# Moving small ScalarE and VectorE steps to other slots in a windowed graph-attention kernel

**Profile.** How to read it: one execution, slowest core, us unless ns; L and a number is a source line. 1 busy time by engine, 2 the same in 40 slices (tenths; PEclk the granted TensorE clock), 3 DMA queues, 4 the chain that set the end, 5 groups by cost and what they waited for, 6 DMA issues and landing times.

```text
span 2521.9 us, 61235 instructions
## 1 busy us (share of the span) xinstructions
PE 2320.3 (92%) x17807; PEld 1784.8 (71%) x17807; DVE 2125.9 (84%) x5603; ACT 2049.1 (81%) x3408; POOL 1723.1 (68%) x1829
## 2 busy tenths in 40 slices
PE   3997899999999999999999999999999999999997
PEld 2775677777777777777777777777777777777775
DVE  4786699888888888888888888888888888888887
ACT  1343989888888888888888889888888888888894
POOL 3566777776777767767776677677667776777770
PEclk8998999999999999999999999999999999999999
DMA  6886444444344444434444444344444444444440
GB/s 182 280 297 227 125 129 131 130 126 118 113 127 117 118 117 127 116 116 120 125 117 114 118 124 122 115 118 123 119 118 118 125 118 116 121 124 118 129 116 24
DMA packets 167573, 330.18 MB, mean 131 GB/s; under 512 B 46331, under 2 KB 92001, under 8 KB 167378
## 3 DMA queue, kind: packets, MB, share of 16 engines
q0 software_dynamic: 90208, 252.28, 34.1%
q1 hardware_dynamic: 77202, 76.35, 10.1%
HBM read 273.42 MB, written 56.64 MB: 131 GB/s over the span
## 4 chain that ended last, share of the span: by engine, by line
PE 30%; DVE 25%; ACT 23%; issue 18%; DMA 2%; DVEq 1%; POOL 0%; SPq 0%; POOLq 0%; ACTq 0%
PE pm L952 9%; ACT e_buf L776 8%; DVE s_buf L1182 5%; ACT e_buf L753 5%; ACT e_buf L786 5%; DVE h_buf L1113 4%; DVE e_buf L1140 4%; PE z_ps L893 4%; PE z_ps L890 3%; DVE sel L1168 3%; PE z_ps L850 3%; PE pm L926 3%; PE pm L905 3%; ACT selT L772 2%; DVE yx L1156 1%
## 5 line engine op out<-in xcount | busy, mean ns | idle before, releaser
L658 POOL DMA_INDIRECT s_buf<-sent_rows,src_i x1605 | 1603.0, 999 | 630.4 <-issue 468.1
L952 PE MATMUL pm<-s_buf,sel 128*128 128x264 f32 x3210 | 817.0, 398 | 4.0 <-DVE y L1187 4.0
L1113 DVE SCALAR_TENSOR_TENSOR h_buf<-e_buf,z_ps 128x512 f32<-128x512 f32 (+1 forms) x856 | 538.4, 651 | 250.0 <-ACT e_buf L753 177.6
L952 PEld LDWEIGHTS pm<-s_buf,sel 128*128 128x128 f32 x3210 | 598.7, 197 | 88.2 <-DVE s_buf L1182 4.8
L893 PE MATMUL z_ps<-selT,r_buf 128*128 128x512 f32 (+1 forms) x1712 | 584.8, 423 | 0.0
L776 ACT ACTIVATE e_buf<-e_buf 128x1024 f32<-128x1024 f32 (+1 forms) x428 | 431.2, 1007 | 150.6 <-DVE e_buf L1140 140.0
L890 PE MATMUL z_ps<-ident,s_buf 128*128 128x128 f32 x3210 | 495.6, 274 | 25.7 <-DVE h_buf L1113 13.6
L890 PEld LDWEIGHTS z_ps<-ident,s_buf 128*128 128x128 f32 x3210 | 400.5, 141 | 138.6 <-DVE h_buf L1113 34.0
L1182 DVE TENSOR_TENSOR s_buf<-s_buf,pm 128x1024 f32<-128x1024 f32 (+1 forms) x428 | 487.2, 1138 | 1.6 <-ACT s_buf L764 1.6
L753 ACT ACTIVATE e_buf<-e_buf 128x512 f32<-128x512 f32 (+1 forms) x856 | 469.4, 597 | 6.9
L786 ACT ACTIVATE e_buf<-e_buf 128x1024 f32<-128x1024 f32 (+1 forms) x428 | 430.5, 1006 | 10.3
(11 more groups left out here) (108 smaller groups left out, 1510.0 us busy)
## 6 DMA issues: line engine op xcount, KB each, us to landing
r_buf<-received_rows SPq DMA_DIRECT2D x107, 256.0 KB
s_buf<-sent_rows,src_i POOLq DMA_INDIRECT x1605
received_rows<-rhl POOLq DMA_DIRECT2D x98, 256.0 KB, 3.3
x_buf<-in_x_dram SPq DMA_DIRECT2D x106, 128.0 KB
out_dram<-y_buf SPq DMA_DIRECT2D x106, 128.0 KB
sent_rows<-sr POOLq DMA_DIRECT2D x98, 128.0 KB, 3.1
xt<-in_x_dram SPq DMA_DIRECT2D x97, 128.0 KB, 3.5
sel<-dst_padded POOLq DMA_DIRECT2D x3, 781.5 KB, 6.2
```

What stands on the lines that cost most here:

```text
L658: pool.indirect_dma_start(out=s_buf[:, k, t, 0:D], out_offset=None, in_=s_dram, in_offset=bass.IndirectOffsetOnAxis(ap=src_i[:, k, t:t + 1 ...
L952: last = pe.matmul(acc_ps, sel[:, j.buf, t, :], s_buf[:, j.buf, t, :], start=t == 0, stop=h == GROUPS - 1 and t + GROUPS >= TILES)
L1113: dve.scalar_tensor_tensor(h_buf[:, par, hf, 0:w], e_buf[:, par, hf, 0:w], 0.5, z_ps[:, par, hf, 0:w], ALU.subtract, ALU.mult).then_inc(h_ ...
```

**Timings so far.**

- time, median of 3: 2521.05 us
- profiled execution, its own time: 2523.52 us
- profiled execution, span: 2521.9 us
- TensorE (PE) busy: 2320.3 us, 92%
- VectorE (DVE) busy: 2125.9 us, 84%
- ScalarE (ACT) busy: 2049.1 us, 81%
- GpSimd (POOL) busy: 1723.1 us, 68%
- mean granted TensorE clock: 0.978
- the chain that ended last: PE 30%, DVE 25%, ACT 23%, issue 18%

**Task.**

```python
sent = jnp.einsum('ed,dhk->ehk', nodes[senders], Wi) + bi
recv = jnp.einsum('ed,dhk->ehk', nodes[receivers], Wj) + bj
x = mish(sent + recv)                      # x * tanh(softplus(x))
logits = jnp.einsum('ehk,k->eh', x, a_w) + a_b
maxs = jax.ops.segment_max(logits, receivers, num_segments=n)
unnorm = jnp.exp(logits - maxs[receivers])
denom = jax.ops.segment_sum(unnorm, receivers, num_segments=n)
weights = unnorm / denom[receivers]
out = jax.ops.segment_sum(sent * weights[:, :, None], receivers, num_segments=n).reshape(n, -1)
result = _layernorm(nodes + out)           # (x - mean) / sqrt(var + 1e-5)
```

**Patch.** On ScalarE the copies of `logit` and `tcol` move from the head of slot 2 to slot 1, behind the `selT` copy; in slot 0 the weights' Exp goes behind the `selT` copy instead of ahead of it; the Ln and Exp of the inverse root go from slot 0 of the next window to slot 3. On VectorE the Newton steps go to slot 0 and the row scaling from between the two mish products of slot 2 to the end of slot 0; the division into `y` goes ahead of the message product of slot 1 and the residual sum from slot 2 to the end of slot 1; the layer-norm sums go from slot 3 to slot 2. No instruction is added or taken out.

```diff
 
                     par, cols = g % 2, width(g) * P
 
-                    if g == 2:
+                    j, h = behind(i, g, 1)
+                    if j.exists:
+                        act.wait_ge(ln_done, j.count(GROUPS, h + 1))
+                        w = width(h) * P
+                        for hf in range(2):
+                            act.activation(e_buf[:, 1 - par, hf, 0:w], e_buf[:, 1 - par, hf, 0:w], ACT.Exp,
+                                           scale=-1.0).then_inc(r_done, 1)
+
+                    if i.exists:
+                        act.wait_ge(z_done, i.count(GROUPS, g + 1))
+                        act.activation(e_buf[:, par, :, 0:cols], z_ps[:, par, :, 0:cols], ACT.Exp).then_inc(exp_done, 1)
+
+                    j, h = behind(i, g, -2)
+                    if j.exists:
+                        act.wait_ge(selT_tr, j.count(GROUPS, h + 1))
+                        w = width(h) * P
+                        act.activation(selT[:, par, 0:w], selT_ps[:, 0:w], ACT.Copy).then_inc(selT_done, 1)
+
+                    if g == 1:
                         b, m = i.shift(-1), i.shift(3)
                         if b.exists:
                             act.wait_ge(score_done, b.count(GROUPS, GROUPS))
@@ -745,18 +763,6 @@
                         if b.exists or m.exists:
                             last.then_inc(lt_done, 1)
 
...
                     b = i.shift(-2)
                     if g == 0 and b.exists:
                         act.wait_ge(turned_done, b.count(1, 1))
@@ -765,30 +771,24 @@
                                        turned_ps[:, 0:TILES * HEADS].rearrange("p (j h) -> p j h", h=HEADS),
                                        ACT.Exp).then_inc(p_done, 1)
 
-                    j, h = behind(i, g, -2)
-                    if j.exists:
-                        act.wait_ge(selT_tr, j.count(GROUPS, h + 1))
-                        w = width(h) * P
-                        act.activation(selT[:, par, 0:w], selT_ps[:, 0:w], ACT.Copy).then_inc(selT_done, 1)
+                    b = i.shift(-3)
+                    if g == 3 and b.exists:
+                        act.wait_ge(mv_done, b.count(1, 1))
+                        act.activation(lnv[:, :], mv[:, 1:2], ACT.Ln, bias=eps_sb[:, 0:1]).then_inc(lnv_done, 1)
 
                     if i.exists:
                         act.wait_ge(cut_done, i.count(GROUPS, g + 1))
                         act.activation(e_buf[:, par, :, 0:cols], e_buf[:, par, :, 0:cols], ACT.Square,
                                        bias=1.0).then_inc(sq_done, 1)
 
-                    b = i.shift(-4)
-                    if g == 0 and b.exists:
-                        act.wait_ge(mv_done, b.count(1, 1))
...
+                    if g == 3 and b.exists:
+                        act.wait_ge(lnv_done, b.count(1, 1))
+                        act.activation(rs0[:, :], lnv[:, :], ACT.Exp, scale=-0.5).then_inc(rs0_done, 1)
...
-                    if g == 0 and b.exists:
-                        act.wait_ge(lnv_done, b.count(1, 1))
-                        act.activation(rs0[:, :], lnv[:, :], ACT.Exp, scale=-0.5).then_inc(rs0_done, 1)
...
                     if j.exists:
                         mish(j, h, 1 - par, 0)
 
-                    if g == 1 and fourth.exists:
+                    if g == 0 and fourth.exists:
                         refine_a(fourth.count(1))
-                    if g == 2 and fourth.exists:
-                        dve.wait_ge(y_free, fourth.count(1, 1))
-                        scale_rows(fourth.buf, fourth.count(1))
-
-                    if g == 1 and fourth.exists:
+                    if g == 0 and fourth.exists:
                         refine_b(fourth.count(1))
 
...
                     if g == 1 and third.exists:
                         dve.wait_ge(out_done, third.count(GROUPS, GROUPS))
                         dve.tensor_scalar(den[:, :], acc_ps[:, D:ROW], 1e-30, None, ALU.max).then_inc(den_done, 1)
-                    if g == 1 and fourth.exists:
+                    if g == 0 and fourth.exists:
                         refine_c(fourth.count(1))
                     if g == 1 and third.exists:
                         dve.wait_ge(den_done, third.count(1, 1))
                         dve.reciprocal(rden[:, :], den[:, :]).then_inc(rden_done, 1)
                     if g == 2 and third.exists:
-                        dve.wait_ge(acc_read, third.count(1, 1))
-                        dve.wait_ge(x_in[third.buf], third.uses(16))
-                        if fourth.exists:
-                            dve.wait_ge(y_done, fourth.count(1, 1))
-                        dve.tensor_tensor(yx[:, :], y[:, :], x_buf[:, third.buf, :], ALU.add).then_inc(yx_done, 1)
-                    if g == 3 and third.exists:
                         dve.wait_ge(yx_done, third.count(1, 1))
                         dve.bn_stats(stats[:, :], yx[:, :]).then_inc(stats_done, 1)
 
...
+                    if g == 1 and third.exists:
+                        dve.wait_ge(rden_done, third.count(1, 1))
+                        dve.tensor_tensor(y[:, :].rearrange("p (h c) -> p h c", h=HEADS),
+                                          acc_ps[:, 0:D].rearrange("p (h c) -> p h c", h=HEADS),
+                                          rden[:, :, None].broadcast_to([P, HEADS, HD]), ALU.mult).then_inc(acc_read, 1)
+                    if g == 0 and fourth.exists:
+                        refine_d(fourth.count(1))
+
                     j, h = behind(i, g, 8)
                     if j.exists:
...
+                    if g == 0 and fourth.exists:
+                        dve.wait_ge(y_free, fourth.count(1, 1))
+                        scale_rows(fourth.buf, fourth.count(1))
                     if g == 1 and third.exists:
-                        dve.wait_ge(rden_done, third.count(1, 1))
-                        dve.tensor_tensor(y[:, :].rearrange("p (h c) -> p h c", h=HEADS),
...
-                    if g == 1 and fourth.exists:
-                        refine_d(fourth.count(1))
-                    if g == 3 and third.exists:
+                        dve.wait_ge(acc_read, third.count(1, 1))
+                        dve.wait_ge(x_in[third.buf], third.uses(16))
+                        if fourth.exists:
+                            dve.wait_ge(y_done, fourth.count(1, 1))
+                        dve.tensor_tensor(yx[:, :], y[:, :], x_buf[:, third.buf, :], ALU.add).then_inc(yx_done, 1)
+                    if g == 2 and third.exists:
                         dve.wait_ge(stats_done, third.count(1, 1))
                         dve.sem_inc(dve_passed, 1)
                         dve.bn_aggr(mv[:, :], stats[:, :]).then_inc(mv_done, 1)
```

More of the change, by code:

```diff
@@ L746, in slot @@
                             last.then_inc(lt_done, 1)
-                    j, h = behind(i, g, 1)
-                    if j.exists:
-                        act.wait_ge(ln_done, j.count(GROUPS, h + 1))
-                        w = width(h) * P
[L752 to L758, removed]
                     b = i.shift(-2)
@@ L777, in slot @@
                                        bias=1.0).then_inc(sq_done, 1)
-                    b = i.shift(-4)
-                    if g == 0 and b.exists:
-                        act.wait_ge(mv_done, b.count(1, 1))
-                        act.activation(lnv[:, :], mv[:, 1:2], ACT.Ln, bias=eps_sb[:, 0:1]).then_inc(lnv_done, 1)
+                    if g == 3 and b.exists:
+                        act.wait_ge(lnv_done, b.count(1, 1))
+                        act.activation(rs0[:, :], lnv[:, :], ACT.Exp, scale=-0.5).then_inc(rs0_done, 1)
                     if i.exists:
@@ L1183, in slot @@
                                           ALU.mult).then_inc(msg_done, 1)
+                    if g == 0 and fourth.exists:
+                        dve.wait_ge(y_free, fourth.count(1, 1))
+                        scale_rows(fourth.buf, fourth.count(1))
                     if g == 1 and third.exists:
-                        dve.wait_ge(rden_done, third.count(1, 1))
-                        dve.tensor_tensor(y[:, :].rearrange("p (h c) -> p h c", h=HEADS),
-                                          acc_ps[:, 0:D].rearrange("p (h c) -> p h c", h=HEADS),
-                                          rden[:, :, None].broadcast_to([P, HEADS, HD]), ALU.mult).then_inc(acc_read, 1)
-                    if g == 1 and fourth.exists:
-                        refine_d(fourth.count(1))
-                    if g == 3 and third.exists:
+                        dve.wait_ge(acc_read, third.count(1, 1))
[4 more added lines that the diff above has]
+                    if g == 2 and third.exists:
                         dve.wait_ge(stats_done, third.count(1, 1))
```

**Outcome.** New time over old: 1.0057, so slower.

The change makes the kernel slower. The median is 2536.2 us (2531.9 to 2538.55, 4 runs) against 2522.2 us for the kernel before in the same comparison; the ratio is 1.0057, with a 95% interval of 1.0038 to 1.0076. The prediction was 2464 us, 2438 to 2502, with 0.87 on faster.

What follows compares the result with a forecast made beforehand. The prediction took TensorE to bound the windows, with 88 us of tcol waits in 107 windows: the usual 59 us all gained, most of the longer waits returning. It took 57 us off, giving 2464 us, range 2438 to 2502.

Steps and rivals of the forecast that it cites:

- TensorE's wait for tcol goes away: Slot 2's logit and tcol copies, moved to slot 1, end over two us before TensorE asks, removing its wait.
- The usual 0.55 us of this wait comes back in all 107 windows: TensorE's usual tcol wait, 0.55 us in each of 107 windows, was to be gained in full: 59 us.
- The longer waits mostly return as waits for the mish products: Of TensorE's 88 us tcol wait, most beyond the usual 59 us was expected to return as mish-product waits.
- The way to a slower kernel that I named: Newton steps in slot 0 and later weights delay clamp and messages; TensorE loses 0.2 us more a window: 2542 us, chance 0.06.

**Why the prediction was wrong.**

The prediction was 57 us less time; the median rose by 14 us, from 2522.2 to 2536.2 us. The main cause lies in every fourth window, the one in which the engines branch back to the head of the loop. Behind its branch VectorE stands still twice with nothing to wait for, first for about 3 us and, a few instructions later, once more, in the mean 0.4 us before the change and 1.0 us after. The change puts two Newton steps between VectorE's two mish products of slot 0, and with them the second stop falls ahead of the clamp; before, it fell behind the clamp. ScalarE waits for the clamp, and then TensorE for ScalarE. These windows grew from 23.71 to 24.99 us, 28 us over the 22 that were compared. With these two steps alone moved behind the clamp they were 23.82 us and the kernel took 2510.6 instead of 2536.2 us, faster than the kernel before by 0.43%.

**TensorE's wait for tcol goes away: right.** ScalarE copied logit and tcol while it used to idle, and the 81.0 us of waits in 2000 us vanished.

**The usual 0.55 us of this wait comes back in all 107 windows: wrong, the first step that failed.** The windows without a branch went from 20.28 to 20.11 us, so 0.17 us came back. The wait had been lying over a second chain that was as long. VectorE works almost without a gap from the denominator, which it can start when TensorE has finished a window's sums, to the end of the backward scan, whose result TensorE needs for the carry matmul. Two ends of this chain and the carry matmul in the kernel before:

```profile
1532.29 0.17 DVE L1145 TENSOR_SCALAR den<-pm 128x8 f32<-128x8 f32 x1 [0.28 <-PE pm L952]
...
1539.80 0.39 DVE L1201 TENSOR_TENSOR_SCAN bwd<-pm,logit 128x128 f32<-128x128 f32 x1
...
1540.25 0.38 PE L933 MATMUL pm<-fwd,from_before 128*128 128x1 f32 x2
```

and of the chain in the kernel after:

```profile
1539.58 0.17 DVE L1141 TENSOR_SCALAR den<-pm 128x8 f32<-128x8 f32 x1 [0.81 <-PE pm L952]
...
1546.93 0.39 DVE L1201 TENSOR_TENSOR_SCAN bwd<-pm,logit 128x128 f32<-128x128 f32 x1
```

That is 7.90 us before (1539.80 + 0.39 - 1532.29) and 7.74 us after. From the end of the scan to the next denominator TensorE's work takes 12.36 us in both, so the stretch sets the window: 7.92 + 12.36 before and 7.75 + 12.36 after, in the mean. VectorE was already the one waited for: the carry matmul started 0.06 us after the end of the scan in the kernel before too, with the tcol wait still in it. The trace before showed it, had the question been put, for TensorE's weight load for the carry waited for the scan:

```profile
PEld pm L933 <- DVE bwd L1201: 29.8, 79, 1.2
```

What came back is what VectorE's stretch lost. With ScalarE's two reorderings alone, and VectorE's instructions as before, it fell from 7.92 to 7.77 us; a wait of 0.09 us for ScalarE ahead of a mish product in it had gone, since the copies no longer held ScalarE up. Moving the layer-norm sums out of that stretch, and nothing else, shortened the windows without a branch by another 0.29 us, which shows that the stretch sets them.

**The longer waits mostly return as waits for the mish products: too mild, the second step that failed.** I expected the part of the wait above the usual 0.55 us to turn mostly into waits for the mish products, and read the mean of 0.89 us as scatter among like windows. It is one window in four: 22 windows of 23.71 us among others of 20.28. (So 2000 us hold about 94.6 windows and not 98.7, and the wait came to 92 us instead of 88; that error is small.) What makes them long is VectorE's branch, 2.83 us without an instruction in the timeline of before. I took the waits as a sum and did not ask which windows they belong to, so I missed that instructions put right behind the branch can cost more than elsewhere. With two steps of that size added to the kernel before at that place, ordinary windows stayed at 20.31 us, windows with a branch grew by 1.48 us, and the kernel took 2559.3 against 2523.2 us.

**The way to a slower kernel that I named was half right.** I gave 0.06 to a slower kernel, in which the Newton steps and the later weights hold up clamp and messages, the old wait stays and every window loses 0.2 us, about 2542 us. The Newton steps do hold up the clamp. The weights behind the selection copy showed no cost: with ScalarE's two reorderings alone, which include them, the kernel took 2484.7 us, 1.5% less than before. That the 2536.2 us lie near 2542 is chance: the old wait went, three windows in four became shorter, and the loss is 1.28 us in every fourth.

**A second cost lies in TensorE's clock.** The granted clock and busy times after, in the window with a branch, around TensorE's wait of 1.67 us that ended at 1525.58 us (columns: stretch, length, busy time of PE, PEld, DVE, ACT and POOL with their instruction counts, granted clock, DMA share, GB/s):

```profile
1507.00:1525.50 18.50, 15.00 (x118) 10.83 (x116) 14.12 (x38) 13.62 (x22) 11.88 (x13) 1.00 0.41 116
1526.00:1529.60 3.60, 3.60 (x11) 2.67 (x11) 3.60 (x11) 3.57 (x8) 1.14 (x1) 0.53 0.26 73
```

Before, around the tcol wait of 2.06 us that ended at 1597.78 us:

```profile
1586.00:1597.80 11.80, 9.35 (x64) 6.52 (x62) 8.44 (x23) 8.27 (x17) 8.76 (x10) 1.00 0.43 121
1597.80:1602.50 4.70, 4.70 (x32) 3.72 (x32) 4.27 (x11) 4.41 (x6) 0.72 (x1) 0.64 0.38 116
```

With ScalarE's two reorderings alone, over a whole window with a branch:

```profile
1480.00:1503.00 23.00, 20.57 (x161) 15.23 (x161) 19.37 (x52) 19.02 (x31) 14.98 (x16) 1.00 0.39 113
```

Behind the long waits the granted clock, 0.53 and 0.64 in these stretches, falls close to the lower of its two levels, 1.2 of 2.4 GHz, and such a window is 1.3 us (before) to 1.6 us (after) longer than one with a branch and no fall: 24.01 against 22.70, 25.58 against 23.95. With ScalarE's reorderings alone no stop of TensorE in these windows was longer than 1.0 us and the clock stayed at full speed in all 22. This explains why that kernel is 38 us faster than before although its ordinary windows gained only 0.15 us: 17 falls of 1.3 us are 22 us, the 66 ordinary windows gained 10 us, and the first and last windows 6 us. It does not explain why the change is slower than before: 14 of 22 windows had the fall after, 17 before.

It does explain most of what VectorE's other moves cost. With the Newton steps behind the clamp the kernel still took 26 us more than with ScalarE's reorderings alone (2510.6 against 2484.7). Its windows with a branch were as long where the clock did not fall, 22.76 against 22.63 us; in the 14 where it fell they took 24.43 us, some 23 us in all. TensorE's long stop there is the one for the backward scan, 1.65 us and more. With the layer-norm sums moved behind the scan it was 1.25 to 1.34 us, and the clock fell in 5 windows. The division, the residual sum and the row scaling were not run by themselves.

What stays open: why VectorE's first stop behind the branch averages 3.50 us after and 2.96 us before. It is 2.98 us in the kernel with the layer-norm sums behind the scan, which keeps the Newton steps where the change put them, so their place is not the cause. The traces show only that the first fetch of instructions starts later, in the mean 1.65 us after the branch instead of 1.09 us.

**What to carry to other kernels.**

Before a wait is booked as gain, look for the chain that runs under it: follow the waiting engine to its next wait and add up what the other engine does until then; only what the wait has above that chain comes back, and in three windows of four that was nothing here. Where the mean of a wait is well above its usual size, list it window by window, since a loop whose branch comes every few windows can have one long window among them, and work put right behind the branch on the engine that others wait for can be paid there. Keep the first instructions behind a branch to those that another engine needs, put small housekeeping steps behind them, and look in the new trace where the stops fall.

**What the runs showed of the hardware.**

VectorE stood still for 2.8 to 3.7 us behind its loop branch, in each of the 22 turns of all six kernels, and then a second time. In the mean of each kernel the second stop ended 5.4 to 5.9 us after the branch and lasted 0.4 to 1.9 us. In the kernel before, that second stop came after four instructions; with two tiny ones added to the program it came after one. The Trainium skill, "Runtime: NRT & Kernel Launch", section "Instruction fetch mechanics", says that a taken branch whose target is not in the instruction memory makes the engine fetch it by DMA before it can go on. The 2.83 us that VectorE spent without an instruction behind one branch of the kernel before agree with it, and so do the DMA records. The page of the kernel before has this queue for the program itself (packets, MB, share):

```profile
q14 instruction: 137, 1.12, 0.1%
```

That is 8 KB a packet, and in the records of all six traces three such packets follow behind every one of these branches. In all 132 turns, 22 of each kernel, VectorE's first stop ended 2.0 to 2.6 us after the start of the first packet (mean 2.06 us), and its second stop 1.7 to 2.0 us after the start of the second (mean 1.8 us), wherever in the program that stop fell. So both stops end with the arrival of instructions, as far as their times can show it; that the second one falls where the next piece of the program begins fits this, but was not tested by itself.

In the windows with a branch TensorE's clock fell in 17 of 22 where TensorE had one stop of 2.0 us (before), in 14 of 22 where the longest was mostly 1.65 to 1.75 us (after, and with the Newton steps behind the clamp), in 5 of 22 with two stops of 1.25 us and more, most under 1.5 us (layer-norm sums behind the scan), and in none where no stop was longer than 1.0 us (ScalarE's reorderings alone). In the first and the last of these TensorE's idle time in such a window was nearly the same, 2.6 and 2.4 us. How a loss was split counted here about as much as its sum; no run changed the split alone.
